# Transformer stage of a fused kernel: the feed-forward's input rows transferred from GpSimd's queue, and a new order at a layer's opening and in the feed-forward

## The chip, the cores and the metric

The kernel runs on one core of one Trainium2 chip. Its time is the device time of one launch in microseconds (us). Before the change the median of three runs was 6418.69 us (6411.32 to 6422.56). The engines are PE (TensorE), DVE (VectorE), ACT (ScalarE), POOL (GpSimd) and SP (SyncE, which here only issues transfers). They run their own instruction streams in order and meet through semaphores.

## The reference

Eight blocks in a row each add to a stream x of 32 sequences, 128 positions and 128 channels; each reads a layer-normalised x. The change is in the second block, a transformer of six layers, which works on z, the normalised stream. Every layer is, cut down:

```
def shift_tokens(t):                    # second half of the channels from the row before
    a, s = split(t, 2, -1)
    return concat([a, pad_one_row_above(s)[:, :-1]], -1)

for i in range(6):
    x = attn_layer(shift_tokens(x), Wqkv[i], q_scale[i], k_scale[i], Wo[i]) + x
    x = ffn_layer(shift_tokens(x), ln_g[i], ln_b[i], W1[i], b1[i], W2[i], b2[i]) + x

attn_layer: q, k, v = x @ Wqkv, 16 heads of 64
            q, k = l2norm(q) * q_scale, l2norm(k) * k_scale, then rotary embedding
            windows of 32 queries see 64 keys (own window and the one before), scale 8, softmax
            out @ Wo
ffn_layer:  xn = layernorm(x) * g + b;  a, gate = split(xn @ W1 + b1)   # 341 columns each
            (a * gelu(gate)) @ W2 + b2
```

## The kernel before, in words

**Data.** z lies in SBUF as [128 positions, 32 sequences, 128 channels], fp32. In a layer every sequence passes attention, and then, in groups of four (GB = 4, eight groups), the feed-forward.

**Attention.** The work is cut into 64 units a layer: 32 sequences times two halves of the heads (h = 0, 1). `attention_layer` (line 539) runs the same software pipeline on every engine. A turn has four slots, one unit entering in each; the unit that entered j slots ago has age j. PE's slot: transpose queries and keys of age 2 (L740), queries and keys of age 0 (L726), values of age 1 (L732), transpose the probabilities of age 3 (L762), scores of age 2 (L748, L754), sum over values of age 3 (L773). DVE: normalise and rotate age 1 (L935, L941), probabilities of age 3 (L962), norms of age 0 (L913, L918), `rotate_sum` of age 1 (L948), row maxima (L953), inverse norms (L923 to L930), addition of the sum to z (L971). ACT: logarithm and exponential that give the guess of the inverse norms (L1120, L1124), copies out of PSUM, the exponentials of the softmax. POOL: `rotate_partner` (L1232), two instructions a unit; DVE's L948 waits for them. The turns are: the first one, written out, with `opening` in place of `slot` where an engine has one; a loop over turns 1 to 14; the last full turn, written out, with `late(s)` after each slot; and three or four slots that drain the pipeline, with `ending`.

**Value windows.** SP copies each unit's values into the layout of the windows with eight transfers inside SBUF (L663). Before them it waits for ACT's copies of the values and for DVE's L971 of the unit that used the buffer last. PE's L773 waits for their landing. SP's queue is in order: whatever stands before a unit's eight issues delays them.

**Folded weights.** Wo is multiplied into the values' part of Wqkv once a layer, so values come out already projected. In the first turn PE transposes (L784) and, after slot 0, multiplies (`fold_output_weights`, L795); DVE copies one half of the result to SBUF (L984) and ACT the other (L1155). PE waits for both (`wvo_ready`) before slot 1. DVE's copy stands after its whole slot 0, the inverse norms with their wait for ACT's guess among it.

**Feed-forward.** For group g `shifted_rows` (line 690) copies z into a buffer fz[g % 2] with two transfers: channels 0 to 63 of all 128 partitions (L699), channels 64 to 127 of 127 partitions moved down by one (L700). Both are made of runs of 256 bytes. For groups 2 to 7 it first waits until DVE has normalised group g - 2 out of the same buffer (`f_xn`). In the kernel before all of it is on SP: groups 0 and 1 after slots 0 and 1 of the last full turn of attention, groups 2 to 7 after attention. Then DVE takes statistics (L1009, L1013), POOL computes the inverse deviation (L1246, L1248), DVE normalises (L1021), PE transposes (L833), ACT scales (L1180), PE multiplies by W1 (L850, L851), ACT applies gelu (L1189), DVE multiplies (L1029), PE multiplies by W2 (L858), POOL adds the bias to z (L1255) and DVE adds the result (L1036). `ffn_layer` walks 14 slots; group g is at age j in slot g + j. DVE's slot: normalise age 2, statistics of age 1, addition of age 5 (L1036), products of age 3, product of age 2. PE's L850 of a later group waits for L1036, which frees its bank of PSUM. `statistics` of groups 0 and 1 and `normalise_rows` of them stand in the last turns of attention.

**Layer's end.** PE, ACT and POOL wait for the last L1036 before the next layer; SP loads the next attention weights (L672 to L676) once PE has signalled `attn_free`, but behind its last `shifted_rows`.

Of the kernel before, what the change touches and what calls it, by code (L numbers as in the profile page):

```python
# [16 lines left out]
WIDE = 2  # L17
GB = 4
ROUNDS = B // GB // WIDE
# [512 lines left out]
PAIRS = 2  # L532
# [58 lines left out]
def local_transformer(nc, a, k, ps):  # L591

    QK = 2 * HG
    with ExitStack() as ctx:
# [55 lines left out]
        with nc.Block() as block:  # L650
            @block.sync
            def _(sp):
                def values_windows(l, p, h, n, following):

                    sp.wait_ge(v_ready[p], n[2][2 * h + 1])
                    sp.sem_inc(passed, 1)
                    sp.wait_ge((z_half, z_done)[h][1 - p], n[1] if p == 0 else sp.snap(n[4] + 2))
                    sp.sem_inc(passed, 1)
                    for r in range(2):
                        for w in range(NW):  # L660
                            t0 = WINDOW * max(w - 1, 0)
                            rows = WINDOW * (w + 1) - t0
                            sp.dma_start(vwin[h][DH * (r + 1) - rows:DH * (r + 1), w, :, :], vx[l][t0:t0 + rows, r, :, :]  # L663
                                         ).then_inc(vwin_ready[l], 16)

                with sp.Fori(0, DEPTH) as layer:
# [20 lines left out]
                    sp.dma_start(bcol[:, :], row("ln_b").rearrange("o d -> d o")).then_inc(ffn_loaded, 16)  # L687
                    sp.dma_start(b2[:, :], row("b2").rearrange("o d -> (o d)").partition_broadcast(128)).then_inc(ffn_loaded, 16)

                    def shifted_rows(g):  # L690

                        l = g % WIDE
                        for p in range(PAIRS):
                            sp.wait_ge(z_done[p], layer * TURNS + (GB // PAIRS * (g + 1) + 1))
                            sp.sem_inc(passed, 1)
                        if g >= WIDE:
                            sp.wait_ge(f_xn[l], layer * ROUNDS + g // WIDE)
                            sp.sem_inc(passed, 1)
                        sp.dma_start(fz[l][:, :, 0:64], z[:, GB * g:GB * g + GB, 0:64]).then_inc(f_shifted[l], 16)  # L699
                        sp.dma_start(fz[l][1:128, :, 64:128], z[0:127, GB * g:GB * g + GB, 64:128]).then_inc(f_shifted[l], 16)  # L700

                    def late(s):
                        if s < WIDE:
                            shifted_rows(s)

                    attention_layer(sp, layer, lambda n: None, lambda age: values_windows(*age[1]) if age[1] else None, (), late)
                    for g in range(WIDE, FFN_GROUPS):
                        shifted_rows(g)

            N_FFN_LOADS = 12  # L710

# [1 line left out]
            def _(pe):  # L713
# [89 lines left out]

                def opening(s, age):
                    if s == 1:
                        pe.wait_ge(wvo_ready, layer * 2 + 2)
                        pe.sem_inc(passed, 1)
                    slot(age)
                    if s == 0:
                        fold_output_weights()  # L810

# [90 lines left out]
            def _(dve):  # L902
# [74 lines left out]
                        nc.vector.tensor_copy(wvT[:, 4 * j:4 * j + 4, :].rearrange("p c n -> p (c n)"), ps[:, 6 + j, :]).then_inc(wvT_ready, 1)  # L977

                def opening(s, age):
                    slot(age)  # L980
                    if s == 0:
                        dve.wait_ge(wvo_ps, layer + 1)
                        dve.sem_inc(passed, 1)
                        nc.vector.tensor_copy(wvo[1], ps[:, 6:8, :]).then_inc(wvo_ready, 1)  # L984

                def slot(age):
                    if age[1]:
# [51 lines left out]
                def ffn_slot(group):  # L1039
                    if group(2) is not None:  # L1040
                        normalise_rows(*counts[group(2)])
                    if group(1) is not None:
                        statistics(*counts[group(1)])
                    if group(5) is not None:
                        add_group(*counts[group(5)])
                    if group(3) is not None:
                        product(*counts[group(3)], 2)
                        product(*counts[group(3)], 1)
                    if group(2) is not None:
                        product(*counts[group(2)], 0)  # L1050
# [172 lines left out]
            def _(pool):  # L1223
# [16 lines left out]
                def slot(age):  # L1240
                    if age[0]:
                        rotate_partner(*age[0])

                def inverse_deviation(l, g, done, third):
                    pool.wait_ge(f_moments[l], done)
                    nc.gpsimd.tensor_tensor(fve[l][:, :], fmv[l][:, :, 1], k["eps"][:, 0:GB], ALU.add).then_inc(f_eps[l], 1)  # L1246
                    pool.wait_ge(f_eps[l], done)
                    nc.gpsimd.tensor_tensor(frs[l][:, :], fve[l][:, :], k["minus_half"][:, 0:GB], ALU.pow).then_inc(f_rs[l], 1)  # L1248

                def add_out_bias(l, g, done, third):  # L1250
# [3 lines left out]
                        pool.wait_ge(z_done[l], ends)  # L1254
                    nc.gpsimd.tensor_tensor(fzb[l], z[:, GB * g:GB * g + GB, :], bc(b2[:, :], 1, GB), ALU.add).then_inc(f_zb[l], 1)  # L1255

                def ffn_slot(group):
                    if group(1) is not None:
                        inverse_deviation(*counts[group(1)])
                    if group(4) is not None:  # L1260
                        add_out_bias(*counts[group(4)])

                with pool.Fori(0, DEPTH) as layer:
# [14 lines left out]
                    last.then_inc(tabs_ready, 1)  # L1278
                    pool.wait_ge(tabs_ready, layer * 2 + 2)
                    pool.sem_inc(passed, 1)  # L1280
                    attention_layer(pool, layer, begin, slot)
                    pool.wait_ge(ffn_loaded, layer * (16 * N_FFN_LOADS) + 16 * N_FFN_LOADS)
                    ffn_layer(ffn_slot)

# [1292 lines left out]
```

## Time and profile before

| | |
|---|---|
| median of three runs | 6418.69 us |
| profiled execution, its own time | 6416.11 us |
| its span | 6414.4 us |
| mean granted TensorE clock | 0.929 |
| busy share PE / DVE / ACT / POOL | 82% / 74% / 63% / 41% |
| transformer layers (start of L1272 to the next) | 619.9, 1227.7, 1833.7, 2441.9, 3050.8, 3658.2 us |

All times are in microseconds from the start of the span. Engine rows count computing; SPq rows are SP's own instructions, and the duration of a transfer's row is the time that its issue took, not that of the data. "[1.79 <-X]" at the end of a timeline row is how long the engine stood idle before it and what released it; "issue" means that the profile shows no releaser.

### The profile page before, as it was taken

How to read it: one execution, taken by the hardware profiler on the slowest of the kernel's cores; microseconds unless marked ns; L12 is line 12 of the kernel's file. 1: busy time of each engine (PE TensorE's matmuls, PEld its weight loads, DVE VectorE, ACT ScalarE, POOL GpSimd, SP SyncE). 2: the span in 40 equal slices, each digit the busy share in tenths (PEclk: the TensorE clock that was granted, in tenths of full speed). 3: DMA queues.
4: the chain of work that ended last, by engine and by line, in shares of the span. 5: the costliest groups of instructions: out<-in, count | busy, mean ns of one | idle time of the engine just before them, and what ended most of it. 6: DMA issues, size and time to landing. Idle time of an engine off the chain costs nothing. (4 is left out here: it accounts for less than half of the span.)

```text
span 6414.4 us, 168386 instructions
## 1 busy us (share of the span) xinstructions
PE 5290.9 (82%) x63263; PEld 3343.0 (52%) x63263; DVE 4754.3 (74%) x9259; ACT 4070.8 (63%) x11684; POOL 2619.5 (41%) x1870
## 2 busy tenths in 40 slices
PE   3665999899889988998899899979278999688885
PEld 2232555455555555555555555557256666455553
DVE  4766999599869977996899599957876222788874
ACT  3765888488758866885788488834144333577762
POOL 4765444244434433443444244410000000799970
PEclk8777999999999999999999999989689999899987
DMA  1000444244424433443344244410000000000000
GB/s 46 2 3 19 119 116 115 74 117 117 112 78 117 118 92 95 118 117 85 104 118 115 74 117 115 112 28 0 26 1 0 0 0 0 1 0 0 0 0 13
DMA packets 316436, 398.66 MB, mean 62 GB/s; under 512 B 119150, under 2 KB 137796, under 8 KB 315972
## 3 DMA queue, kind: packets, MB, share of 16 engines
q1 hardware_dynamic: 316228, 395.96, 23.5%
q8 instruction: 122, 2.00, 0.1%
q14 instruction: 86, 0.70, 0.0%
HBM read 28.79 MB, written 2.10 MB: 5 GB/s over the span
## 5 line engine op out<-in xcount | busy, mean ns | idle before, releaser
L1232 POOL TENSOR_TENSOR p_sq<-p_qn,p_tabB 128x512 f32<-128x512 f32 x768 | 1359.2, 1789 | 1703.7 <-DVE p_qn L935 1703.7
L1137 ACT ACTIVATE ps<-ps,p_nm 128x64 f32<-128x64 f32 x3072 | 891.9, 296 | 239.5 <-DVE p_nm L953 238.7
L726 PE MATMUL ps<-p_wqkv,p_zT 128*128 128x512 f32 x1536 | 763.7, 620 | 191.6 <-DVE k_z L971 163.6
L1137 ACT ACTIVATION_READ_ACCUMULATOR ps<-ps,p_nm 128x1 f32 x3072 | 662.8, 216 | 0.0
L913 DVE TENSOR_REDUCE p_ss<-p_sq 128x16 f32<-128x1024 f32 x384 | 467.5, 1218 | 59.0 <-ACT p_sq L1115 36.7
L726 PEld LDWEIGHTS ps<-p_wqkv,p_zT 128*128 128x128 f32 x1536 | 263.8, 191 | 456.7 <-issue 452.1
L948 DVE TENSOR_TENSOR p_rope<-p_rope,p_sq 128x1024 f32<-128x1024 f32 x384 | 470.7, 1226 | 36.9 <-POOL p_sq L1232 9.7
L935 DVE TENSOR_TENSOR p_qn<-ps,p_rn 128x1024 f32<-128x1024 f32 x384 | 468.0, 1219 | 24.8 <-issue 24.4
L941 DVE TENSOR_TENSOR p_rope<-p_qn,p_tabA 128x1024 f32<-128x1024 f32 x384 | 470.4, 1225 | 13.1
L1111 ACT COPY p_vx<-ps 128x512 f32<-128x512 f32 x768 | 461.5, 601 | 19.2 <-PE ps L732 14.9
L740 PE MATMUL ps<-k_ident,p_rope 128*128 128x128 f32 x3072 | 418.7, 280 | 62.1 <-DVE p_rope L948 38.9
L773 PE MATMUL ps<-p_vwin,p_qkT 128*32 128x128 f32 x12288 | 425.8, 280 | 40.7 <-issue 29.2
L2035 POOL TENSOR_TENSOR p_ve<-p_mv,k_eps 128x4 f32<-128x4 f32 x24 | 4.8, 199 | 1105.9 <-DVE p_mv L2020 1105.0
L1115 ACT ACTIVATE p_sq<-ps 128x1024 f32<-128x1024 f32 x384 | 409.0, 1065 | 53.7 <-PE ps L726 53.7
L1128 ACT COPY p_qkT<-ps 128x1024 f32<-128x1024 f32 x384 | 401.9, 1046 | 37.9 <-PE ps L740 37.9
L740 PEld LDWEIGHTS ps<-k_ident,p_rope 128*128 128x128 f32 x3072 | 333.3, 142 | 160.9 <-ACT p_vx L1111 90.1
L1400 PE MATMUL ps<-p_prod,k_ident 128*128 128x308 f32 x1280 | 401.2, 463 | 0.5 <-POOL p_prod L1706 0.5
L732 PE MATMUL ps<-p_wo,p_zT 128*128 128x512 f32 x768 | 366.4, 600 | 11.8 <-DVE p_qn L935 11.8
L1706 POOL TENSOR_TENSOR p_prod<-p_hat,p_at 128x1540 f32<-128x1540 f32 x128 | 353.9, 2766 | 39.8 <-DVE p_at L1558 39.8
L1142 ACT COPY p_qkT<-ps 128x512 f32<-128x512 f32 x384 | 224.9, 586 | 227.8 <-PE ps L762 227.6
L732 PE MATMUL ps<-p_wqkv,p_zT 128*128 128x512 f32 x768 | 366.5, 600 | 0.0
L496 POOL TENSOR_TENSOR p_ring<-p_featT,p_proj 128x308 f32<-128x308 f32 x512 | 341.4, 706 | 48.6 <-ACT p_proj L453 28.8
(396 smaller groups left out, 11565.0 us busy)
## 6 DMA issues: line engine op xcount, KB each, us to landing
p_vwin<-p_vx SPq DMA_DIRECT2D x2304, 128.0 KB
p_vwin<-p_vx SPq DMA_DIRECT2D x768, 64.0 KB
p_wqkv<-in_L_ffn_Wqkv_dram SPq DMA_DIRECT2D x18, 512.0 KB
p_fz<-k_z SPq DMA_DIRECT2D x48, 128.0 KB
p_fz<-k_z SPq DMA_DIRECT2D x48, 127.0 KB
p_wo<-in_L_ffn_Wo_dram SPq DMA_DIRECT2D x6, 512.0 KB
k_moe_w<-in_L_ffn_W_dram SPq DMA_DIRECT2D x1, 2048.0 KB
out_dram<-k_x SPq DMA_DIRECT2D x1, 2048.0 KB
```

Source lines behind the costliest of these rows:

```text
L726: last = nc.tensor.matmul(ps[:, 2 * l + j, :], zT[p][:, :], wqkv[:, j, h, :], start=True, stop=True)
L732: nc.tensor.matmul(ps[:, 2 * l + j, :], zT[p][:, :], wvo[h][:, j, :], start=True, stop=True).then_inc(v_ps[p], 1)
L740: last = nc.tensor.transpose(ps[:, 2 * l + j, c * 128:(c + 1) * 128], rope[l][:, j, 2 * c:2 * c + 2, :].rearrange("p h d -> p (h d)"), k[" ...
L773: last = nc.tensor.matmul(half_sum(l)[WINDOW * w:WINDOW * (w + 1), :], pT[l].rearrange("p h d -> p (h d)")[:, 128 * c + WINDOW * w:128 * c ...
L913: nc.vector.tensor_reduce(ss[l][:, :], sq[l][:, :, :], AX.X, ALU.add).then_inc(norm[l], 1)
L935: nc.vector.tensor_tensor(qn[l][:, :, :, :].rearrange("p a h d -> p (a h) d"), ps[:, 2 * l:2 * l + 2, :].rearrange("p a (h d) -> p (a h) d ...
L941: nc.vector.tensor_tensor(rope[l][:, :, :, :], qn[l][:, :, :, :], bc(tabA[:, :, :], 2, HG), ALU.mult).then_inc(ropeA_ready[l], 1)
L948: nc.vector.tensor_tensor(flat, flat, ropeB[l][:, :, :].rearrange("p h d -> p (h d)"), ALU.add).then_inc(rope_ready[l], 1)
L1111: nc.scalar.copy(vx[l][:, j, :, :].rearrange("p c n -> p (c n)"), ps[:, 2 * l + j, :]).then_inc(v_ready[p], 1)
L1115: nc.scalar.activation(sq[l][:, :, :].rearrange("p h d -> p (h d)"), ps[:, 2 * l:2 * l + 2, :].rearrange("p a n -> p (a n)"), ACT.Square). ...
L1137: last = nc.scalar.activation(own, own, ACT.Exp, bias=nm[l][:, one], accum_out=den[l][:, one])
L1232: last = nc.gpsimd.tensor_tensor(out[:, :, :, half * H2:(half + 1) * H2], qn[l][:, :, :, (1 - half) * H2:(2 - half) * H2], bc(tabB[:, :, h ...
```

## The change

Three things. First, `shifted_rows` moves from SP's program to POOL's: groups 0 and 1 after POOL's slots 0 and 1 of the last full turn, groups 2 to 7 at the head of POOL's feed-forward slots. Second, at the opening PE does the second unit's queries and keys before it waits for the folded weights, and DVE copies its half of them between the floored norms and the inverse norms of the first unit. Third, in DVE's feed-forward slot the addition (age 5) goes ahead of the statistics (age 1).

```diff
--- before.py
+++ after.py
@@ -687,25 +687,7 @@
                     sp.dma_start(bcol[:, :], row("ln_b").rearrange("o d -> d o")).then_inc(ffn_loaded, 16)
                     sp.dma_start(b2[:, :], row("b2").rearrange("o d -> (o d)").partition_broadcast(128)).then_inc(ffn_loaded, 16)
 
-                    def shifted_rows(g):
-
-                        l = g % WIDE
-                        for p in range(PAIRS):
-                            sp.wait_ge(z_done[p], layer * TURNS + (GB // PAIRS * (g + 1) + 1))
-                            sp.sem_inc(passed, 1)
-                        if g >= WIDE:
-                            sp.wait_ge(f_xn[l], layer * ROUNDS + g // WIDE)
-                            sp.sem_inc(passed, 1)
-                        sp.dma_start(fz[l][:, :, 0:64], z[:, GB * g:GB * g + GB, 0:64]).then_inc(f_shifted[l], 16)
-                        sp.dma_start(fz[l][1:128, :, 64:128], z[0:127, GB * g:GB * g + GB, 64:128]).then_inc(f_shifted[l], 16)
-
-                    def late(s):
-                        if s < WIDE:
-                            shifted_rows(s)
-
-                    attention_layer(sp, layer, lambda n: None, lambda age: values_windows(*age[1]) if age[1] else None, (), late)
-                    for g in range(WIDE, FFN_GROUPS):
-                        shifted_rows(g)
+                    attention_layer(sp, layer, lambda n: None, lambda age: values_windows(*age[1]) if age[1] else None)
 
             N_FFN_LOADS = 12
 
@@ -803,9 +785,13 @@
 
                 def opening(s, age):
                     if s == 1:
+                        queries_keys(*age[0])
                         pe.wait_ge(wvo_ready, layer * 2 + 2)
                         pe.sem_inc(passed, 1)
-                    slot(age)
+                        values(*age[1], 0)
+                        values(*age[1], 1)
+                    else:
+                        slot(age)
                     if s == 0:
                         fold_output_weights()
 
@@ -977,11 +963,15 @@
                         nc.vector.tensor_copy(wvT[:, 4 * j:4 * j + 4, :].rearrange("p c n -> p (c n)"), ps[:, 6 + j, :]).then_inc(wvT_ready, 1)
 
                 def opening(s, age):
-                    slot(age)
                     if s == 0:
+                        norms(*age[0])
+                        floor_norms(*age[0])
                         dve.wait_ge(wvo_ps, layer + 1)
                         dve.sem_inc(passed, 1)
                         nc.vector.tensor_copy(wvo[1], ps[:, 6:8, :]).then_inc(wvo_ready, 1)
+                        inverse_norms(*age[0])
+                    else:
+                        slot(age)
 
                 def slot(age):
                     if age[1]:
@@ -1039,10 +1029,10 @@
                 def ffn_slot(group):
                     if group(2) is not None:
                         normalise_rows(*counts[group(2)])
+                    if group(5) is not None:
+                        add_group(*counts[group(5)])
                     if group(1) is not None:
                         statistics(*counts[group(1)])
-                    if group(5) is not None:
-                        add_group(*counts[group(5)])
                     if group(3) is not None:
                         product(*counts[group(3)], 2)
                         product(*counts[group(3)], 1)
@@ -1241,6 +1231,16 @@
                     if age[0]:
                         rotate_partner(*age[0])
 
+                def shifted_rows(l, g, done, third):
+
+                    for p in range(PAIRS):
+                        pool.wait_ge(z_done[p], layer * TURNS + (GB // PAIRS * (g + 1) + 1))
+                    if g >= WIDE:
+                        pool.wait_ge(f_xn[l], layer * ROUNDS + g // WIDE)
+                    pool.sem_inc(passed, 1)
+                    pool.dma_start(fz[l][:, :, 0:64], z[:, GB * g:GB * g + GB, 0:64]).then_inc(f_shifted[l], 16)
+                    pool.dma_start(fz[l][1:128, :, 64:128], z[0:127, GB * g:GB * g + GB, 64:128]).then_inc(f_shifted[l], 16)
+
                 def inverse_deviation(l, g, done, third):
                     pool.wait_ge(f_moments[l], done)
                     nc.gpsimd.tensor_tensor(fve[l][:, :], fmv[l][:, :, 1], k["eps"][:, 0:GB], ALU.add).then_inc(f_eps[l], 1)
@@ -1254,7 +1254,13 @@
                         pool.wait_ge(z_done[l], ends)
                     nc.gpsimd.tensor_tensor(fzb[l], z[:, GB * g:GB * g + GB, :], bc(b2[:, :], 1, GB), ALU.add).then_inc(f_zb[l], 1)
 
+                def late(s):
+                    if s < WIDE:
+                        shifted_rows(*counts[s])
+
                 def ffn_slot(group):
+                    if group(0) is not None and group(0) >= WIDE:
+                        shifted_rows(*counts[group(0)])
                     if group(1) is not None:
                         inverse_deviation(*counts[group(1)])
                     if group(4) is not None:
@@ -1278,7 +1284,7 @@
                     last.then_inc(tabs_ready, 1)
                     pool.wait_ge(tabs_ready, layer * 2 + 2)
                     pool.sem_inc(passed, 1)
-                    attention_layer(pool, layer, begin, slot)
+                    attention_layer(pool, layer, begin, slot, (), late)
                     pool.wait_ge(ffn_loaded, layer * (16 * N_FFN_LOADS) + 16 * N_FFN_LOADS)
                     ffn_layer(ffn_slot)
```

## Rows read from the trace of the kernel before

**Rows 1.** Groups by line: busy, mean ns, idle before and its releasers.

```profile
L726 PE MATMUL ps<-p_wqkv,p_zT 128*128 128x512 f32 x1536 | 763.7, 620 | 191.6 <-DVE k_z L971 163.6 <-DVE p_wo L984 25.3 <-ACT p_zT L1100 2.7
...
L773 PE MATMUL ps<-p_vwin,p_qkT 128*32 128x128 f32 x12288 | 425.8, 280 | 40.7 <-issue 29.2 <-DMA p_vwin<-p_vx 6.8 <-ACT p_qkT L1142 4.6
...
L850 PE MATMUL ps<-p_fxT,p_w 128*128 128x512 f32 (+1 forms) x288 | 151.2, 607 | 26.7 <-DVE k_z L1036 16.2 <-ACT p_fxT L1180 5.7 <-DVE p_qn L1029 4.7
```

**Rows 2.** Line L663's durations, then SP's timeline: start, duration, instruction, count.

```profile
L663 SPq DMA_DIRECT2D p_vwin<-p_vx x3072: 537/595/6377, 638.9 to 4185.0; - x192
...
1123.01 0.76 SPq L700 DMA_DIRECT2D p_fz<-k_z  x1
1124.03 6.34 SPq L663 DMA_DIRECT2D p_vwin<-p_vx  x1
...
1135.85 11.28 SPq L663 DMA_DIRECT2D p_vwin<-p_vx  x16
```

**Rows 3.** Timeline of PE, end of attention in the first layer.

```profile
1117.06 1.96 PE L726 MATMUL ps<-p_wqkv,p_zT 128*128 128x512 f32 x4 [0.56 <-DVE k_z L971]
...
1123.94 1.08 PE L773 MATMUL ps<-p_vwin,p_qkT 128*32 128x128 f32 x32 [1.79 <-DMA p_vwin<-p_vx]
...
1129.96 0.66 PE L762 MATMUL ps<-k_ident,p_qn 128*128 128x128 f32 x4
...
1130.77 0.84 PE L754 MATMUL ps<-p_qkT 64*32 64x32 f32 x64
1137.47 1.94 PE L773 MATMUL ps<-p_vwin,p_qkT 128*32 128x128 f32 x32 [5.87 <-issue]
...
1147.59 1.12 PE L833 MATMUL ps<-k_ident,p_fxn 128*128 128x128 f32 x4
```

**Rows 4.** Timeline of DVE, the same stretch.

```profile
1126.62 1.19 DVE L935 TENSOR_TENSOR p_qn<-ps,p_rn 128x1024 f32<-128x1024 f32 x1
...
1139.67 0.29 DVE L971 TENSOR_TENSOR k_z<-k_z,ps 128x128 f32<-128x128 f32 x1 [6.32 <-PE ps L773]
```

**Rows 5.** Busy times by window: stretch, PE, PEld, DVE, ACT, POOL, clock, DMA.

```profile
1137.00:1153.00 16.00, 12.73 (x150) 8.38 (x151) 6.15 (x23) 4.74 (x19) 1.22 (x2) 0.51 0.49 128
```

**Rows 6.** POOL: timeline, then durations (ns, min/median/max) of L1248 and L1255.

```profile
1118.12 3.53 POOL L1232 TENSOR_TENSOR p_sq<-p_qn,p_tabB 128x512 f32<-128x512 f32 x2 [4.17 <-DVE p_qn L935]
...
1131.65 1.97 POOL L1248 TENSOR_TENSOR p_frs<-p_fve,k_minus_half 128x4 f32<-128x4 f32 x1
...
L1248 POOL TENSOR_TENSOR p_frs<-p_fve,k_minus_half x48: 1006/1017/1972, 1131.7 to 4242.2; 128x4 f32<-128x4 f32 x48
...
L1255 POOL TENSOR_TENSOR p_rope<-k_z,p_b x48: 1257/1266/1274, 1168.1 to 4256.8; 128x512 f32<-128x512 f32 x48
```

**Rows 7.** Timeline of PE, SP and DVE, feed-forward of the first layer.

```profile
1165.10 0.61 PE L833 MATMUL ps<-k_ident,p_fxn 128*128 128x128 f32 x4
...
1165.81 0.69 SPq L700 DMA_DIRECT2D p_fz<-k_z  x1
...
1173.50 0.62 PE L833 MATMUL ps<-k_ident,p_fxn 128*128 128x128 f32 x4
...
1175.16 0.87 DVE L1009 BATCH_NORM_STATS2 p_fst<-p_fz 128x6 f32<-128x128 f32 x4 [1.76 <-DMA p_fz<-k_z]
...
1183.52 0.61 PE L833 MATMUL ps<-k_ident,p_fxn 128*128 128x128 f32 x4
```

**Rows 8.** Timeline of PE, DVE and POOL, opening of the second layer.

```profile
1233.24 2.06 PE L795 MATMUL ps<-p_wo,p_sq 64*128 64x128 f32 x32 [0.79 <-DVE p_sq L977]
...
1239.12 1.22 DVE L935 TENSOR_TENSOR p_qn<-ps,p_rn 128x1024 f32<-128x1024 f32 x1
...
1239.50 3.75 PE L726 MATMUL ps<-p_wqkv,p_zT 128*128 128x512 f32 x4 [4.21 <-DVE p_wo L984]
...
1240.41 3.52 POOL L1232 TENSOR_TENSOR p_sq<-p_qn,p_tabB 128x512 f32<-128x512 f32 x2 [11.31 <-DVE p_qn L935]
...
1245.69 1.23 DVE L948 TENSOR_TENSOR p_rope<-p_rope,p_sq 128x1024 f32<-128x1024 f32 x1
```

## The prediction

> **What bounds the kernel now.** I read the page's busy shares first: no engine is full, so what counts is where TensorE waits in the transformer, whose six layers of about 608 us are most of the span. Next the groups of instructions by line, where the waits stand that the change could touch [rows 1]. Ahead of L773 (sum over values) TensorE lost 29.2 us put down to "issue" and 6.8 us to a transfer of value windows; ahead of L850 (feed-forward) 16.2 us to DVE's L1036. Then the timelines, which place them: the first in the last turns of attention, the second inside the feed-forward; and they show a third, ahead of L726 (queries and keys) at each layer's opening. The steady turns between, 7.7 us a slot, are not touched.
>
> **The end of attention: SP's queue.** In the timeline of SP, two issues for the feed-forward's rows (L699, and L700 with 0.76 us) stand between windows of values, and then the next windows' issue, 0.6 us in the median, lasts 6.34 us [rows 2]. The first pair of the layer, 14 us sooner, is followed by one like it. The long one always follows the 127-partition copy (L700) when something is queued right behind it, so I read it as that copy holding the queue. TensorE pays twice: 1.79 us and 5.87 us before L773 [rows 3]. The releaser of the 5.87 us is not named, but the unit's eight issues, of which the 6.34 us one is the first, end just ahead of the next unit's at 1135.85 [rows 2], shortly before 1137.47. The change takes both pairs off SP. I rebuild the tail of the first layer from its rows, from the last queries and keys at 1117.06 to the first feed-forward transpose L833 at 1147.59, 30.5 us:
> - Without the 1.79 us the sum starts at 1122.15, DVE adds it, does its statistics (1.3 us) and reaches L935 at about 1125.9, not 1126.62 [rows 4]. So only 0.7 of the 1.79 us comes through, for DVE's own work is late next.
> - The second sum starts where the scores end, 1130.9, and ends at 1132.0, not 1139.4. DVE's addition, statistics and normalisation, which follow in a row from 1139.67 to 1142.3, take 2.6 us [rows 4] and end at 1135.0; the reciprocal and probabilities take 0.9 us, to 1135.9.
> - From the turn of the probabilities to the scores' end TensorE took 1.65 us (1129.96 to 1131.61), the sum takes 1.08 [rows 3], with starts some 3.1 us, so L833 comes at 1139.0: 21.9 us after the start.
> The granted clock over 1137 to 1153 was 0.51, the lower level of 1.2 GHz, after the idle 5.87 us [rows 5]; L773 took 1.94 us there and 1.08 at full clock [rows 3]. If the clock still falls, 1.7 us of this is lost (23.6 us). Middle 22.7 us, a gain of 7.8. The first layer's waits before L773 are 7.7 us, those of all six 36.0 [rows 1]: scaled by them the six gain 37 us, six times the first layer 47. I take 40.
>
> **What the two pairs cost on POOL.** No row shows POOL issuing a DMA. The low end is SP's issue of the same pair, 2 x 0.76 = 1.5 us; the high end is that plus the hold behind it, 1.5 + 6.34 = 7.9 us [rows 2]. In the queue before and behind stand rotations of 3.53 us with 4.17 us idle between them [rows 6], and DVE's L948 waits for each. So up to 4.2 us a pair is free; over it the layer pays the excess twice. I estimate from POOL's pace over 512 elements of a row, 1.27 us [rows 6], as each copy has 508 or 512 runs: two copies, 3 us with their start. It is nearer the low end, and hidden. A warning stands in the trace: POOL's L1248, 1.02 us in the median, took 1.97 us where DVE worked at the same time [rows 6]. At twice the price, 6 us, the attention would lose 2 x 1.8 x 6 = 22 us.
> The Trainium skill speaks to this: "DMA: Bandwidth & Descriptors", section "SWDGE vs HWDGE vs iDMA", says that a GpSimd core writes the descriptors into rings in SBUF, which DVE can lock it out of in its two-port modes. That is a reason for the doubled price, not for another sum.
>
> **The feed-forward.** A slot there is 8.40 us when TensorE is not held (L833 at 1165.10, 1173.50) and 10.02 us when it is (1173.50, 1183.52) [rows 7]. In the long ones DVE waits 1.76 us for the copied rows before its statistics, issued by SP at 1165.81 and 9.4 us on their way; only behind them it does L1036, and TensorE waits for that. Two of the five slots from group 2 to 7 are long in every layer: twelve waits make the 16.2 us of [rows 1], 1.35 each. The new order puts L1036 ahead of the statistics: its sum is long there (down ended before 1173.50), so that wait goes even if the copy is as slow as now. What is late next is the copy: the statistics would wait about 1.0 us, and the product behind them would come when its gelu is ready anyway, 1176.5. Gain 2 x 1.62 x 6 = 19 us. On POOL each slot then holds the pair (3), L1246 and L1248 (1.3) and L1255 (1.3): 5.6 of 8.4 us. The slack is 2.8 us, so a pair may take 5.8 us.
> How long the copy is on its way decides about a loss here. By these rows it is 9.4 us, while the 128-partition copy ahead of it moves nearly the same bytes and does not hold the issue behind it. The Trainium skill, same page, "Why a DMA increments its semaphore by 16 and not by 1", says that a copy of 127 partitions goes to one DMA engine from SP, but from GpSimd may be spread over all 16. By that, the rows come well ahead of the statistics and the sum above stands; the trace agrees as far as one slow copy goes. Against the change speaks the same page, "Issuing engines are not separate DMA queues": another issuer saves only the time of issuing. By it the copy stays at 9.4 us, a rival below.
>
> **The opening.** TensorE folds the output weights (L795, from 1233.24 to 1235.3), then stands 4.21 us (25.3 over six layers [rows 1]) until DVE has copied them (L984, just ahead of L935 at 1239.12), and only then does the second queries and keys, in 3.75 us [rows 8]. Moved ahead of the wait they start at 1235.3 and end by 1239.0 even at the low clock. DVE's copy comes forward to 1235.4, into time in which DVE waited for ACT's guess; L935 then starts where the copy of 1.2 us does now, at 1238.0 and not 1239.12 (-1.1). Next: values from 1239.2, norms of the second at 1240.4. POOL's rotation starts 1.1 us sooner and ends at 1242.8 (it ended at 1243.93), and L948 follows it at 1242.8, where it stood at 1245.69 [rows 8]. So 4.2 us of waiting go and POOL's rotation is late next: 2.85 us a layer, 17 us in all. Low end 1.1 x 6 = 7 us, if another step of DVE's chain is late; high end 4.2 x 6 = 25 us.
>
> **Moved and costed at nothing.** SP, freed of the six later pairs, issues the next layer's attention weights right after attention, not behind the last pair. They meet the copies of groups 3 and 4, which have several us of slack; uncovered it would be 1 or 2 us a layer. POOL's inverse deviation of group 1 now stands behind the pair of group 2; DVE reads it some 4 us later, so a pair up to 5 us is hidden.
>
> **Sum.** -40 - 19 - 17 = -76 us. The profiled execution took 6416.1 us (span 6414.4) against a median of 6418.7: 6416.1 - 76 = 6340, and 2.6 us more for the median, 6343 rounded.
>
> **Rivals.**
> - R1, a dear pair that nearly fits. POOL needs X = 5 to 6.5 us for it. Attention pays 2 x 6 x (X - 4.2), the feed-forward's 5 x 6 slots pay X - 5.8 each: 10 to 49 us back, 28 at X = 6, about 6371. For it: L1248 beside DVE. Against: POOL's 1.27 us for 512 elements.
> - R2, slower than before: POOL becomes the bound, or the copy stays slow. Place: the feed-forward's slots. By the same two terms the pair eats the 76 us from X = 7.2 on; at the upper bound 7.9 they take 107, and the sum is +31, 6450. If instead the copy still takes 9.4 us, it starts X later, of which the new order forgives some 0.5: for X = 3 a slot is 2.5 us over 8.4, 30 x 2.5 = 75 us back, about 6418; for X = 5, 135 us back, 6478. For it: the bytes and runs of the copy stay as they are. Against: its partner of 128 partitions, with the same runs, holds no queue (L700's issue right behind it takes 0.76 us).
> - R3, the tail keeps its wait: the 5.87 us is DVE's or ACT's chain after all, and SP's hold was beside it. Then only feed-forward and opening pay: 6418.7 - 36 = 6383. Against: SP's issues end just before L773 starts.
> - R4, the long issue on SP is not from L700 but from fetching unrolled code, and stays. Against: it comes at L699 and at the weights' load too, always behind L700; for it, shorter ones of 1.3 to 1.9 us that have no L700 ahead. Time as R3.
>
> **Numbers.** Forecast (within 20 us of 6343) 0.50, R1 0.18, R3 and R4 together 0.16, R2 0.14, none of these 0.02. Its own range: 6320 (clock kept, opening at its high end) to 6365. The range for 8 in 10 reaches over R1 to R3: 6315 to 6400. What this kernel's measurement can tell from no change is about 0.2%, 13 us. Faster than 6406: the first three, 0.84; within: a small part of R2 around 6418, 0.05; slower 0.11.
>
> **What would show it.** Right: SP's timeline without an issue of 6 us among windows; no wait over 1 us before L773 in the last turns, L833 some 22 us after the last L726; rotations of POOL at the same spacing through the last turn; L833 every 8.4 us from group 2 to 7 and no wait for a transfer before the statistics; L726 a slot after L795 without a wait, L948 in the opening 2.9 us sooner. Wrong: POOL's rotations 61 and 62 late (R1), slots over 9 us with DVE waiting for the copies or POOL's L1246 late (R2), 6 us issues still there (R4).

## The result and the profile after

The changed kernel took 6750.12 us (four runs, 6748.43 to 6760.4) against 6420.62 for the kernel before beside it: ratio 1.0518, 95% interval 1.05 to 1.0536. I had forecast 6343, with 6315 to 6400 for 8 in 10. It is 330 us slower, and outside my range on the other side.

The page of the kernel after: busy time, GpSimd's queue, a group by line (busy, mean ns | idle before), and the two transfers (KB, median us to landing).

```profile
PE 5386.0 (80%) x63263; PEld 3420.9 (51%) x63263; DVE 4787.5 (71%) x9259; ACT 4075.4 (60%) x11684; POOL 2868.2 (43%) x1966
...
q0 software_dynamic: 27648, 14.00, 3.4%
...
L755 PE MATMUL ps<-p_vwin,p_qkT 128*32 128x128 f32 x12288 | 427.0, 281 | 36.4 <-DMA p_vwin<-p_vx 31.8
...
L1242 POOL DMA_DIRECT2D p_fz<-k_z x48 | 219.6, 4575 | 336.4 <-issue 336.4
...
p_fz<-k_z POOLq DMA_DIRECT2D x48, 128.0 KB, 9.0
p_fz<-k_z POOLq DMA_DIRECT2D x48, 127.0 KB, 17.9
```

L1242 is the copy of 127 partitions, L1241 the one of 128. Lines of the kernel after that are named below: L708 is L726 of before (queries and keys), L722 is L740 (transposes of queries and keys), L755 is L773, L819 is L833, L999 is L1009, L1222 is L1232 (rotation). Ahead of 36 of its 48 issues POOL stands 336.4 us in sum, for "issue", which means that the page names no releaser; DVE's statistics (L999) then wait for that copy. L755 waits about as much as before [rows 1], but now by name for the value windows. The source line of L1242 in the kernel after:

```profile
L1242 POOL DMA_DIRECT2D p_fz<-k_z x48: 4567/4572/4594, 1107.2 to 4548.2; - x48
its engine sat idle before it (us, times) until:
  issue: 336.4, 36
who waited for it (us, times):
  DVE p_fst L999: 311.4, 39
...
DMA to landing us min/median/max: 15.9/17.9/21.7
```

So the same copy takes POOL 4.57 us to issue where SP took 0.76 [rows 2], and is 17.9 us on its way, not 9.4. POOL's timeline in the kernel after, end of attention and then a slot of the feed-forward:

```profile
1106.17 0.99 POOL L1241 DMA_DIRECT2D p_fz<-k_z  x1
1107.16 4.59 POOL L1242 DMA_DIRECT2D p_fz<-k_z  x1
1111.75 2.52 POOL L1222 TENSOR_TENSOR p_sq<-p_qn,p_tabB 128x512 f32<-128x512 f32 x2
1114.19 0.81 POOL L1241 DMA_DIRECT2D p_fz<-k_z  x1
1128.86 4.58 POOL L1242 DMA_DIRECT2D p_fz<-k_z  x1 [13.86 <-issue]
1133.45 2.47 POOL L1222 TENSOR_TENSOR p_sq<-p_qn,p_tabB 128x512 f32<-128x512 f32 x2
...
1172.39 4.58 POOL L1242 DMA_DIRECT2D p_fz<-k_z  x1 [11.67 <-issue]
1176.99 0.21 POOL L1246 TENSOR_TENSOR p_fve<-p_fmv,k_eps 128x4 f32<-128x4 f32 x1
1177.28 1.03 POOL L1248 TENSOR_TENSOR p_frs<-p_fve,k_minus_half 128x4 f32<-128x4 f32 x1
1180.17 0.81 POOL L1241 DMA_DIRECT2D p_fz<-k_z  x1 [1.86 <-DVE p_fxn L1011]
1191.11 4.57 POOL L1242 DMA_DIRECT2D p_fz<-k_z  x1 [10.13 <-issue]
```

The first copy of a layer is issued at once. Six of the seven later ones stand (36 times in six layers), until the one before has landed: DVE's statistics for the copy of 1172.39 start at 1190.91, and POOL's next L1242 at 1191.11. In the trace it is so every time: all 36 start 0.33 to 0.34 us after the landing of the L1242 before. The one that does not stand, group 2's, comes 4 to 6 us after that landing. The rotation of 1133.45 had its input long before; it is queued behind the standing copy. DVE and then PE in the kernel after:

```profile
1172.19 0.87 DVE L999 BATCH_NORM_STATS2 p_fst<-p_fz 128x6 f32<-128x128 f32 x4 [6.81 <-DMA p_fz<-k_z]
...
1190.91 0.87 DVE L999 BATCH_NORM_STATS2 p_fst<-p_fz 128x6 f32<-128x128 f32 x4 [11.44 <-DMA p_fz<-k_z]
```

```profile
1117.38 1.95 PE L708 MATMUL ps<-p_wqkv,p_zT 128*128 128x512 f32 x4 [0.56 <-DVE k_z L957]
...
1129.13 1.94 PE L755 MATMUL ps<-p_vwin,p_qkT 128*32 128x128 f32 x32 [6.66 <-DMA p_vwin<-p_vx]
1137.40 1.94 PE L722 MATMUL ps<-k_ident,p_rope 128*128 128x128 f32 x8 [6.34 <-DVE p_rope L934]
...
1155.93 1.12 PE L819 MATMUL ps<-k_ident,p_fxn 128*128 128x128 f32 x4
```

The feed-forward's slot is 18.7 us there: the way of one copy (18.4) and those 0.34 us. The tail pays twice: the windows on SP's queue land late while the copy is on its way, and L722 waits for the rotation behind it. It lasts 38.55 us where it was 30.5 [rows 3].

Differences of such starts give the account of the profiled executions, spans 6414.4, 6746.7 and, for the copy split by partitions (below), 6361.5 us. Each entry is the sum over six layers, but for the last one, which runs from group 7 of the sixth layer to the end; what lies between the rows differs by under 1 us.

| stretch | before | after | split on POOL |
|---|---|---|---|
| layer's start to its fourth queries and keys | 165.6 | 154.4 | 165.3 |
| from there to the last (L726; now L708) | 2822.6 | 2825.3 | 2823.4 |
| tail, to the first feed-forward transpose (L833; now L819) | 177.1 | 221.6 | 137.2 |
| feed-forward, groups 1 to 2 | 58.4 | 90.5 | 57.7 |
| feed-forward, groups 2 to 7 | 271.6 | 527.4 | 251.9 |
| behind the transformer | 2165.6 | 2174.8 | 2173.6 |

The loss of 332 us is 288 in the feed-forward and 45 in the tail. The opening gained 11; 9 us went behind the transformer, where no line was changed. From group 7 to the next layer's start it is 17.4 us in every layer of all three: the earlier loading of weights, put at nothing in the prediction, cost nothing.

### The profile page after: what moved, and what is told of

It is laid out like the page before. It is cut to its first block and busy times, and to the rows that moved or that the text cites. A ratio compares the mean times of both kernels' runs of the same rounds, so it can differ in the third digit from the quotient of the medians.

```text
span 6746.7 us, 168326 instructions
## 1 busy us (share of the span) xinstructions
PE 5386.0 (80%) x63263; PEld 3420.9 (51%) x63263; DVE 4787.5 (71%) x9259; ACT 4075.4 (60%) x11684; POOL 2868.2 (43%) x1966
## 3 DMA queue, kind: packets, MB, share of 16 engines
q0 software_dynamic: 27648, 14.00, 3.4%
## 5 line engine op out<-in xcount | busy, mean ns | idle before, releaser
L1222 POOL TENSOR_TENSOR p_sq<-p_qn,p_tabB 128x512 f32<-128x512 f32 x768 | 1347.3, 1774 | 1641.3 <-DVE p_qn L921 1641.2
L708 PE MATMUL ps<-p_wqkv,p_zT 128*128 128x512 f32 x1536 | 759.7, 617 | 166.1 <-DVE k_z L957 163.5
L722 PE MATMUL ps<-k_ident,p_rope 128*128 128x128 f32 x3072 | 419.8, 280 | 106.2 <-DVE p_rope L934 82.0
L708 PEld LDWEIGHTS ps<-p_wqkv,p_zT 128*128 128x128 f32 x1536 | 263.6, 191 | 430.6 <-issue 424.8
L755 PE MATMUL ps<-p_vwin,p_qkT 128*32 128x128 f32 x12288 | 427.0, 281 | 36.4 <-DMA p_vwin<-p_vx 31.8
L722 PEld LDWEIGHTS ps<-k_ident,p_rope 128*128 128x128 f32 x3072 | 334.3, 142 | 208.7 <-ACT p_vx L1101 107.8
L714 PE MATMUL ps<-p_wo,p_zT 128*128 128x512 f32 x768 | 371.8, 607 | 11.5 <-DVE p_qn L921 11.5
L1242 POOL DMA_DIRECT2D p_fz<-k_z x48 | 219.6, 4575 | 336.4 <-issue 336.4
## 6 DMA issues: line engine op xcount, KB each, us to landing
p_fz<-k_z POOLq DMA_DIRECT2D x48, 127.0 KB, 17.9
```

The lines of the kernel that those rows point to most:

```text
L708: last = nc.tensor.matmul(ps[:, 2 * l + j, :], zT[p][:, :], wqkv[:, j, h, :], start=True, stop=True)
L714: nc.tensor.matmul(ps[:, 2 * l + j, :], zT[p][:, :], wvo[h][:, j, :], start=True, stop=True).then_inc(v_ps[p], 1)
L722: last = nc.tensor.transpose(ps[:, 2 * l + j, c * 128:(c + 1) * 128], rope[l][:, j, 2 * c:2 * c + 2, :].rearrange("p h d -> p (h d)"), k[" ...
L755: last = nc.tensor.matmul(half_sum(l)[WINDOW * w:WINDOW * (w + 1), :], pT[l].rearrange("p h d -> p (h d)")[:, 128 * c + WINDOW * w:128 * c ...
L1222: last = nc.gpsimd.tensor_tensor(out[:, :, :, half * H2:(half + 1) * H2], qn[l][:, :, :, (1 - half) * H2:(2 - half) * H2], bc(tabB[:, :, h ...
```

## The experiments

Short names below: S is the copy of 127 partitions, U its partner of 128. Stretches are measured as in the table. Each ratio is to runs of the kernel before beside it, whose median was 6424.36 us for experiments 1 to 4, 6423.56 for 5 to 8 and 6428.83 for 9 and 10. Stretches come from one profiled execution each.

**1. The new opening alone, in the kernel before.** Its edit is the two `opening` hunks of the change.

> The kernel before with the new opening alone (second queries and keys ahead of the wait, DVE's copy ahead of the inverse norms). In the changed kernel the start of the layer's fourth queries and keys came 1.7 to 3.1 us sooner after the layer's start than before in five of six layers. If that gain is the opening's own, this kernel takes 10 to 15 us less than before (6405 to 6411), and L726 has no wait of 4.2 us for the folded weights. If the opening was part of the loss, it is slower than before.

6418.45 us, ratio 0.9991 (0.9981 to 1.0). Start to fourth queries and keys: 162.5 us over six layers, 3.1 less than before. That is 6 us under the kernel before beside it, where I expected 10 to 15. The opening's edits account for no loss.

**2. Opening and new order, transfers left on SP.**

> The new opening and the new order of addition and statistics, with the rows' transfers left on SP. My prediction's terms for these two are 17 and 19 us; with the opening at its measured 12 us that makes 6387 to 6392. Theory A (the whole loss is the transfers on POOL): this one is faster than before by 25 to 36 us, and slots of the feed-forward are 8.4 us. Theory B (the order of addition and statistics costs something): feed-forward from group 2 to 7 takes longer than the 45.3 us of before.

6396.46 us, 0.9948 (0.9929 to 0.9967). Groups 2 to 7 are 41.97 us in every layer, 8.39 a slot: the order of DVE's work removes the long slots without the move. The tail stays at 29.0 to 29.75 us. It is 28 us faster than before, as theory A said. So the whole loss is that of the edit which is left, the transfers on POOL.

**3. Both copies of 128 partitions, on POOL.** This leaves out the shift by one token of the feed-forward's second half.

```diff
-pool.dma_start(fz[l][1:128, :, 64:128], z[0:127, GB * g:GB * g + GB, 64:128])
+pool.dma_start(fz[l][0:128, :, 64:128], z[0:128, GB * g:GB * g + GB, 64:128])
```

> The changed kernel, but the second copy takes channels 64 to 127 of all 128 partitions without the move down by one row, so the shift of the tokens is left out of the feed-forward; bytes and runs are the same but for one partition. Theory A (127 partitions go to one DMA engine, which holds POOL's queue until it has landed): POOL writes this copy in 0.8 to 1 us instead of 4.6, never idles 8 to 14 us before it, slots are 8.4 us, and the kernel takes about 6340 to 6350 us. Theory C (a copy issued by POOL costs that much whatever its shape): POOL's waits stay and the time stays above 6700 us.

6361.6 us, 0.9899 (0.9882 to 0.9915). Four more runs in the copy, and its line in this kernel reads:

```profile
L1242 POOL DMA_DIRECT2D p_fz<-k_z x48: 747/747/757, 1105.3 to 4175.2; - x48
...
DMA to landing us min/median/max: 2.3/2.4/5.2
```

0.75 us to issue, not 4.57, 2.4 on its way, not 17.9. So it is neither GpSimd's queue as such nor the bytes or runs. This copy differs from S in two things, the 127 partitions and the move by one partition; experiment 5 keeps the move. The time is 12 us over the range expected, and the opening, which gives less than I had put in, may have part in that.

**4. and 5. The copy cut by partitions, on SP and on POOL.** From SP it is experiment 2 with the cut, from POOL the kernel after with it. The count waited for becomes 48 in place of 32.

```diff
-dma_start(fz[l][1:128, :, 64:128], z[0:127, GB * g:GB * g + GB, 64:128])
+dma_start(fz[l][1:113, :, 64:128], z[0:112, GB * g:GB * g + GB, 64:128])
+dma_start(fz[l][113:128, :, 64:128], z[112:127, GB * g:GB * g + GB, 64:128])
```

> New opening, new order, transfers on SP, and the copy of 127 partitions cut into one of 112 and one of 15 partitions. Theory A: the queue's hold comes from the copy of 127 partitions on one engine, so no issue of 6 us is left on SP, TensorE's waits before the sum over values in the last turns go, and the time is about 40 us under the same kernel with the copy in one piece, 6345 to 6355. Rival (the long issue is a fetch of unrolled code): issues of 6 us stay and the time is that of the unsplit one, 6385 to 6395.

> The changed kernel with the copy of 127 partitions cut into 112 and 15, all three copies issued by POOL. Theory A (one engine takes all 508 runs, the next such copy waits on POOL until it has landed): with no copy on a single engine POOL spends about 0.8 us on each, 2.4 us a group, under the 4.2 us free between rotations; feed-forward slots are 8.4 us and the time is that of the two kernels without a one-engine copy, 6355 to 6370 us. Theory C' (POOL pays for every odd shape): the copy of 15 partitions is as dear as that of 127, and the time stays far above 6420.

SP: 6365.75 us, 0.9907 (0.989 to 0.9923), 31 us under experiment 2 where I expected 40. POOL: 6363.16 us, 0.9909 (0.9892 to 0.9925), in its range. The two are alike, and both beat both kernels. Both parts still move the rows down by one partition, so it is not the move: it is a copy of 127 partitions in one piece. The two parts from POOL, then SP's windows in experiment 4 (longest issue 1.7 us where it was 6.38 [rows 2]):

```profile
L1242 POOL DMA_DIRECT2D p_fz<-k_z x48: 717/729/741, 1106.0 to 4172.5; - x48
...
DMA to landing us min/median/max: 2.5/2.5/4.1
...
L1243 POOL DMA_DIRECT2D p_fz<-k_z x48: 566/575/580, 1106.8 to 4173.2; - x48
...
DMA to landing us min/median/max: 2.0/2.1/4.9
```

```profile
L663 SPq DMA_DIRECT2D p_vwin<-p_vx x3072: 537/596/1707, 636.9 to 4125.0; - x192
```

PE in experiment 5, the same tail, with no wait ahead of L755 or L722 above 0.3 us:

```profile
1115.83 1.96 PE L708 MATMUL ps<-p_wqkv,p_zT 128*128 128x512 f32 x4 [0.56 <-DVE k_z L957]
...
1129.44 1.08 PE L755 MATMUL ps<-p_vwin,p_qkT 128*32 128x128 f32 x32
1130.80 1.06 PE L722 MATMUL ps<-k_ident,p_rope 128*128 128x128 f32 x8 [0.28 <-DVE p_rope L934]
...
1138.50 0.66 PE L819 MATMUL ps<-k_ident,p_fxn 128*128 128x128 f32 x4
```

The tail is 22.7 us, as I had forecast for the move.

The traces' packets show the difference too. GpSimd's queue (q0) in experiment 5, all eight groups of six layers; beside it stand 27648 packets and 14.00 MB in the page of the kernel after. Then the same queue in the kernel after over the last 3.7 us of one copy S, from 1205.8 to 1209.5:

```profile
q0 software_dynamic: 6144, 12.54, 0.9%
```

```profile
q0 software_dynamic: 19, 0.07, 6.3%
```

With S in one piece a group has 576 packets, 480 of them of 64 or 48 bytes, which carry none of the rows: the 64 large ones hold all bytes of U and S. With the cut it has 128. At the end of S its packets follow one another at 0.23 us, and 6.3% of 16 engines is one engine's time.

**6. The cut alone, in the kernel before.** No other edit but the count waited for.

> The kernel before with one edit: SP's copy of 127 partitions cut into 112 and 15. Theory A: the hold on SP's queue goes (tails 6 us shorter in each of six layers, 38 us) and the copies land soon enough that the statistics never wait, so slots are 8.4 us without the new order (19 us): 6362 to 6372. Rival: the long slots come from the order of statistics and addition, which is as before here: then only the tails gain, 6382 to 6390.

6377.64 us, 0.993 (0.9913 to 0.9947), some 6 us above what I expected. The tail is 23.3 to 23.8 us, and groups 2 to 7 take 41.98 us with the old order. One cut gives tail and feed-forward without the move and without the new order: the order had only hidden the slow copy, and the move was to get round its hold on SP's queue.

**7. S for one of four sequences.** The other three stay zero (the token before is left out for them).

```diff
-pool.dma_start(fz[l][1:128, :, 64:128], z[0:127, GB * g:GB * g + GB, 64:128])
+pool.dma_start(fz[l][1:128, 0:1, 64:128], z[0:127, GB * g:GB * g + 1, 64:128])
```

> The changed kernel, but the copy of 127 partitions takes one of the group's four sequences (127 runs in place of 508); the moved rows of the other three stay zero, so part of the feed-forward's input is left out. Theory A1 (the price is per run on the one engine): POOL writes it in about a quarter of 4.6 us plus a start, 1.2 to 1.9 us, it lands in 5 to 7 us in place of 17.9, POOL does not stand before the next one, slots are 8.4 us, and the time is 6355 to 6380. Theory A2 (a copy on one engine blocks POOL until it lands however short it is): POOL still idles before it in each slot, and the time is above 6420.

6368.73 us, 0.992 (0.9903 to 0.9937). The time lies in the range of theory A1, but not for its reason. The copy takes 0.56 us to issue where A1 had 1.2 to 1.9, and lands after 2.0 where it had 5 to 7. It does not test the price per run: the trace's packets show it spread, in 16 packets of up to 2 KB, up to 11 of them at once. With 127 runs of 256 bytes, 127 partitions are not sent over one engine.

**8. Only groups 0 and 1 from POOL, the rest from SP.** The two groups have a semaphore of their own (`f_first`).

> The changed kernel, but only groups 0 and 1 are transferred from POOL's queue; groups 2 to 7 are on SP as before. It tells the tail's share of the loss from the feed-forward's. Theory A: from the last queries and keys to the first transpose of the feed-forward the six layers take 34 to 40 us as in the changed kernel (about 29 with all transfers on SP), since POOL stands before its second copy in the last turn; slots of the feed-forward are 8.4 us. Time: 6396 (both orders new, all on SP) + 45 = 6435 to 6450. If the tail's loss needs the later groups, the time is 6396.

6453.14 us, 1.0045 (1.0028 to 1.0062), 3 us over theory A's range. Groups 2 to 7 take 41.97 us, the tail 35.2 to 40.4. Over six layers the tail is 227.4 us, 50 more than before, and the feed-forward 20 less: the two places of loss are separate. POOL in this kernel, second group of the first layer, stands as in the kernel after:

```profile
1127.29 4.57 POOL L1259 DMA_DIRECT2D p_fz<-k_z  x1 [14.64 <-issue]
```

**9. S in two halves by sequences, 127 partitions each.** The count waited for is 48 here as well.

```diff
+pool.dma_start(fz[l][1:128, 0:2, 64:128], z[0:127, GB * g:GB * g + 2, 64:128])
+pool.dma_start(fz[l][1:128, 2:4, 64:128], z[0:127, GB * g + 2:GB * g + GB, 64:128])
```

> The kernel after, with the copy of 127 partitions issued from GpSimd as two: all 127 partitions of two sequences, then all 127 of the other two (254 runs of 256 bytes each instead of 508). Nothing is left out. It asks what makes a copy of 127 partitions go over one engine. Theory N, the number of runs decides (508 runs one engine, 127 runs all engines as in the experiment with one of four sequences): if 254 runs are also spread, each half lands in some 2 to 3 us, GpSimd writes each in under 1 us, and the time is that of the copy split by partitions, 6355 to 6375. Theory P, a copy from 127 partitions with more than one run in each goes over one engine: each half takes about 8 us on its way and GpSimd some 2.3 us to write; the second half stands behind the landing of the first, so the feed-forward's slot is at least 16 to 18 us and the time 6650 to 6800, as the kernel after.

6533.87 us, 1.0164 (1.0143 to 1.0184): between the two theories. By kind of copy P is right: a half is not spread. A limit on the number of runs between 127 and 254 would show the same and is not excluded. By number P missed, as the next copies hardly stand (6 times, 18.3 us in all). L1242, then POOL's timeline in this kernel, where L1243 is the second half:

```profile
L1242 POOL DMA_DIRECT2D p_fz<-k_z x48: 3612/3615/3641, 1104.7 to 4341.4; - x48
...
DMA to landing us min/median/max: 9.0/9.1/12.1
```

```profile
1115.17 3.61 POOL L1242 DMA_DIRECT2D p_fz<-k_z  x1
1121.74 3.62 POOL L1243 DMA_DIRECT2D p_fz<-k_z  x1 [2.96 <-issue]
...
1180.37 0.81 POOL L1241 DMA_DIRECT2D p_fz<-k_z  x1 [1.57 <-DVE p_fxn L1011]
1181.18 3.62 POOL L1242 DMA_DIRECT2D p_fz<-k_z  x1
1184.79 3.62 POOL L1243 DMA_DIRECT2D p_fz<-k_z  x1
1188.42 0.22 POOL L1247 TENSOR_TENSOR p_fve<-p_fmv,k_eps 128x4 f32<-128x4 f32 x1
```

The stand of 2.96 us ends 0.34 us after the landing of the half before last; the half just before, issued at 1115.17 and at least 9.0 us on its way, has not landed. It is the same in all six layers. Groups 2 to 7 take 57.3 to 57.9 us, 11.5 a slot. POOL is busy nearly throughout: 0.81 + 3.62 + 3.62, then L1247, L1249 (1.04) and L1256 (1.25). Here the price of writing sets POOL's pace by itself, without a stand. Over the slots of the split copy that is 345.3 - 251.9 = 93 us.

**10. The old opening, in the kernel of experiment 5.**

> The kernel with the copy split by partitions (112 and 15) from GpSimd and the new order in DVE's feed-forward, but with the old opening of a layer (second queries and keys behind the folded weights). Nothing is left out. It asks what the new opening is worth when nothing else holds the kernel. The prediction's step gave it 17 us (bounds 7 to 25); the experiment with the opening alone showed 5 us at most. If the prediction's step holds here: 6363 + 17 = 6380. If the opening gives what it gave alone (0 to 12 us): 6363 to 6375, middle 6369.

6375.45 us, 0.9922 (0.9907 to 0.9937); its runs are 6371.74 to 6382.75, those of experiment 5 6360.03 to 6367.14. The opening is worth 12 us by the medians, but the kernel before beside this run was 5 us slower too: by the ratios it is 8 us, and their intervals overlap. By the stretch it is 173.8 - 165.3 = 8.5 us. The step's 17 is not borne out.

## Why the prediction was wrong

**The step that failed** is the price of the pair on POOL, and with it the copy's way from there. I took 3 us, with 7.9 as its upper bound, and rows that come well ahead of the statistics. It is 0.81 + 4.57 = 5.4 us where nothing stands, the copy lands after 17.9 us, and the next one stands on POOL until then. From 1114.19 to 1133.44, the second pair of a layer, it is 19.3; in the feed-forward, from 1180.17 to 1195.68, 15.5. Two errors are in it. I scaled by POOL's pace over elements, though the price depends on whether the copy is spread: 0.75 us for 512 runs spread, 4.57 for 508 not. And my upper bound was SP's hold behind one such copy, although the copy's way, 9.4 us, stood in the same trace. Had I let a second copy wait for the first to land, the bound would have been at least that.

The first rival's and the second's formula, 30 slots of X - 5.8, gives 291 us at X = 15.5; against the forecast's 252 the five slots took 276 more. The rival that I gave 0.14 (R2) had the sign and the place, and both of its roads were in part taken: POOL paces the slots, and the copy stays slow. That a copy stands behind the landing of the one before was in no rival, and without it the bounds were too small.

The doubled price that I feared from DVE's work at the same time is not what was seen: L1242 took 4.567 to 4.594 us in all 48 cases.

**The copy's way.** I let "from GpSimd it may be spread" carry the sum. The Trainium skill, "DMA: Bandwidth & Descriptors", section "Why a DMA increments its semaphore by 16 and not by 1", has both: the number of DMA engines is the largest up to 16 that divides both slowest dimensions, one for 127 partitions, and from GpSimd some direct copies go over all 16. Here both are met: 508 and 254 runs landed after 17.9 and 9.1 us, 127 runs after 2.0. By the same rule 112 partitions go over 16 engines, and 2.5 us to landing agrees. Against the change I had weighed the Trainium skill, same page, "Issuing engines are not separate DMA queues", by which another issuer saves only the time of issuing. It had the direction right (the copy stays slow), yet the trace shows more than that change: an issue of 0.76 us became one of 4.57 with a stand of 6.7 to 14.2 us in front.

**The tail**, -40: the mechanism was right (SP's long issue follows S, and was what L773 waited for), and without the slow copy it measured -39.9 us, 22.1 to 23.8 a layer. R3 and R4 fall with that, and R4 again in experiment 4, whose unrolled windows are the same. In the kernel after the wait came back by another road, late windows and a late rotation: +45.

**The feed-forward**, -19: right as far as the order goes, -20 in experiment 2 and -19.7 in experiment 5. In the kernel after the statistics are late by the copy's way, and no order of DVE's can hide that.

**The opening**, -17: over-sized. The wait ahead of the second L726 is gone and the chain to L948 is shorter by nearly what I worked out. It took 12.45 us from L795 to L948 [rows 8], and takes 9.66 (2417.68 to 2427.34) in the fourth layer of experiment 5, -2.8 against -2.85; over six layers it is 15 us shorter (73.5 and 58.3). What follows can run slower: PE in that layer, then the same instructions in the kernel after.

```profile
2430.44 3.62 PE L708 MATMUL ps<-p_wqkv,p_zT 128*128 128x512 f32 x4
```

```profile
2631.24 1.88 PE L708 MATMUL ps<-p_wqkv,p_zT 128*128 128x512 f32 x4
```

The same work takes 3.62 us at a granted clock of 0.50, the lower level of 1.2 GHz, and 1.88 at 1.00, the level of 2.4. The first 28 us of this layer in the kernels before, of experiment 5 and after (busy times, granted clock, DMA share, GB/s):

```profile
2441.90:2469.90 28.00, 19.32 (x138) 10.56 (x139) 15.35 (x22) 11.28 (x23) 8.39 (x8) 0.82 0.23 56
```

```profile
2409.90:2437.90 28.00, 21.54 (x137) 11.34 (x137) 16.03 (x22) 11.40 (x23) 8.36 (x8) 0.70 0.23 56
```

```profile
2612.70:2640.70 28.00, 21.12 (x150) 11.01 (x151) 19.32 (x27) 14.20 (x40) 9.26 (x9) 0.88 0.29 72
```

The mean clock over the first 28 us of the six layers, and the stretch from a layer's start to its fourth queries and keys, go together in all profiled executions:

| opening | kernel: mean clock, stretch over six layers (us) |
|---|---|
| old | before 0.85, 165.6; exp. 6 0.84, 171.0; exp. 10 0.81, 173.8 |
| new | exp. 7 0.88, 154.9; after 0.86, 154.4; exp. 4 0.85, 158.8; exp. 2 0.83, 159.5; exp. 3 0.82, 160.0; exp. 9 0.81, 161.2; exp. 8 0.80, 161.1; exp. 1 0.79, 162.5; exp. 5 0.77, 165.3 |

At a like clock the new opening is 7 to 13 us shorter: 6.8 at 0.85, 12.6 at 0.81. The clock moves it by as much again, from 0.77 to 0.88 with the same opening, and experiment 5 happens to have the lowest: so its stretch shows no gain beside the kernel before. Experiment 4, with the same cut, has 0.85. My sum had left the clock behind L948 as it was. What sets it in a layer is open.

**Nothing more to the sum.** For experiment 5 the table gives -39.9, -19.7 and -0.3, with +8.0 behind the transformer and under 1 us elsewhere; the profiled executions differ by 52.9 where I had 76. The 8 us are in unchanged code: TensorE's busy time there rose by 9.4 us at a clock of 0.88 for 0.89. The profile of every other kernel has it too, from +5 (the opening alone) to +14 (the halves), so the one profile of the kernel before may be on the quick side there; its cause is open.

**What stays open of the main cause.** POOL's stand ends 0.34 us after a landing, all 36 times in the kernel after. Whether it waits for the landing itself or for room for what it writes, no row names. In the halves a copy was written while another such one was still on its way, and stood only for the one before that. So the rule is not one such copy at a time, which speaks for room; no run varied that alone. That the same copy takes 17.9 us from GpSimd and 9.4 from SP is in part its issue: of the copy of 1191.11 no packet moves before 1196.3. Why the rest is longer, some 13 us of packets, was not tried. Nor was why the 480 small packets are there.

## What to carry to other kernels

Before a transfer is moved to another queue, look at the shape of the slow one. Where a copy with a shift has one partition fewer than a full tile, try to cut it into a multiple of 16 and a rest. Here 112 + 15 in place of 127, the only such cut tried, gave 46 us (6423.56, the kernel before beside it, less 6377.64) for one more transfer and a changed count, and the move of queue had nothing left to give (experiments 4 and 5). An upper bound for an unseen price has to hold the case of two such operations in a row, and the longest time that the trace shows for the operation is its least value.

## What the runs showed of the hardware

- Issued from GpSimd, a copy of 127 partitions with 508 runs of 256 bytes took 4.57 us of POOL and 17.9 us to land; 254 runs 3.62 and 9.1; 127 runs 0.56 and 2.0; 512 runs from 128 partitions 0.75 and 2.4.
- Copies of 508 runs do not follow each other freely: all 36 that stood on POOL started 0.34 us after a landing; they stood 336.4 us in sum.
- Such a copy delays its neighbours: L1241 landed after 9.0 us in the median, 2.5 in experiment 5, and value windows on SP's queue came late, 6.66 us of PE's time in the row above.
- DVE's L904 (L918 of before) on 128x16 takes 0.20 us in the median and at most 0.41 in the kernel before. It took 1.20 in all six openings of the new form (so in the kernel after and in every experiment with that opening), beside POOL's rotation, and ended with it. It cost nothing here, since DVE's next instruction needed that rotation; two rows of experiment 5:

```profile
2426.06 1.20 DVE L904 TENSOR_SCALAR p_rn<-p_ss 128x16 f32<-128x16 f32 x1
```

```profile
2423.72 3.52 POOL L1222 TENSOR_TENSOR p_sq<-p_qn,p_tabB 128x512 f32<-128x512 f32 x2 [12.38 <-DVE p_qn L921]
```
